# Four stages on one core: key and value products of 64 rows, two more shifts on GpSimd, and router tables unpacked earlier

### What is the reference?

```python
x = x + tanh(g_xattn[0]) * local_attention(layernorm(x), ctx)      # 16 batches of 64 channels, T = 512, 8 heads, window 16
x = x + tanh(g_ffn[0])   * (layernorm(x) @ W_base.T + b_base + top-2-of-8 low-rank experts of rank 16)
x = x + tanh(g_xattn[1]) * rotary_attention(layernorm(x), ctx)     # 32 query heads, 8 key heads, d_k = 128
x = x + tanh(g_ffn[1])   * (silu(h @ Wg) * (h @ Wu)) @ Wd          # h = layernorm(x), 4-bit weights unpacked in the kernel
```

### What does the change do?

- Keys and values of a tile: instead of one product of 128 rows for both batches' keys and one for their values, one product of 64 rows for each batch, whose 128 columns are keys and values together. The weights `wkv` hold `[Wk, Wv]` twice, above each other; `packed` is 128 columns shorter. ScalarE copies keys and values with 64 partitions at a time, four copies instead of two, from one half of the partitions to the other where need be. The keys' copies wait for both products; the values' copies stand behind the two `high_half` of the step. The first tile's products both stand ahead of the first `queries`.
- Shifts: VectorE takes (0, 1), (2, 3), (8 to 11), (12, 13) in four pieces, GpSimd (4 to 7) and (14, 15) in two; GpSimd's second stands behind its two low halves, VectorE's second behind the softmax. The waits that counted parts count pieces.
- Low-rank stage: the second set of zeros, the tables and `row_indices` stand ahead of the wait for the logits. The rows are normalised by ScalarE, with `shift = -mean * rstd` from VectorE.
- Gate and up: the turn of the last row stands ahead of the second product.

```diff
-        DVE_PARTS = (0, 2, 3)
-        POOL_PART = 1
+        DVE_PIECES = ((0, 2), (2, 2), (8, 4), (12, 2))
+        POOL_PIECES = ((4, 4), (14, 2))
...
                 if s >= 1:
                     low_half(i, 0)
                     low_half(i, 1)
+                if s < NT:
+                    if s >= 1:
+                        pool.wait_ge(prod_used, 2 * s)
+                    products(pool, q[:, :], s, POOL_PIECES[1]).then_inc(pool_prod_ready, 1)
...
             def keys(i):
 
-                act.wait_ge(kv_done, 2 * i + 1)
+                act.wait_ge(kv_done, 2 * i + 2)
...
-                act.activation(kpad[:, i % 2, PAD_L:PAD_L + D], RING[0], ACT.Identity, bias=bias[:, 1:2])\
-                   .then_inc(kv_ready, 1)
+                for b in range(BT):
+                    last = act.activation(kpad[b * C:(b + 1) * C, i % 2, PAD_L:PAD_L + D], RING[b][0:C, :], ACT.Identity,
+                                          bias=bias[0:C, 1:2])
+                last.then_inc(kv_ready, 1)
...
                 if s + 1 < NT:
                     keys(s + 1)
-                    values(s + 1)
                 if 1 <= s <= NT:
                     high_half(i, 0)
                     high_half(i, 1)
+                if s + 1 < NT:
+                    values(s + 1)
...
-                for j in only:
-                    pe.matmul(RING[j - 1], w4[:, j, :], ctxt[:, i, :], start=True, stop=True).then_inc(kv_done, 1)
+                for b in range(BT):
+                    rows = slice(b * C, (b + 1) * C)
+                    pe.matmul(RING[b], views["wkv"][rows, :], ctxt[rows, i, :], start=True, stop=True).then_inc(kv_done, 1)
...
                     if half == 0:
-                        pe.wait_ge(prod_ready, len(DVE_PARTS) * i + 1)
-                        pe.wait_ge(pool_prod_ready, i + 1)
+                        pe.wait_ge(prod_ready, len(DVE_PIECES) * i + 2)
+                        pe.wait_ge(pool_prod_ready, len(POOL_PIECES) * i + 1)
                     else:
-                        pe.wait_ge(prod_ready, len(DVE_PARTS) * (i + 1))
+                        pe.wait_ge(prod_ready, len(DVE_PIECES) * (i + 1))
+                        pe.wait_ge(pool_prod_ready, len(POOL_PIECES) * (i + 1))
...
-            keys_values(0, only=(1,))
+            keys_values(0)
             queries(0)
-            keys_values(0, only=(2,))
```

and in the low-rank stage and gate and up:

```diff
-            for i in range(LORA_ROWS):
-                act.wait_ge(out_done, i + 1)
-                norm_high(act, g, n2, XT2, i)
+            def rows_normalised(i):
+                act.wait_ge(shift_ready, i + 1)
+                if i >= 2:
+                    act.wait_ge(n2["xt_done"], i - 1)
+                act.activation(xn[:, i % 2, :], x[:, i, :], ACT.Identity, scale=g["rstd"][:, i:i + 1],
+                               bias=shift[:, i:i + 1]).then_inc(n2["xn_ready"], 1)
+
+            for i in range(LORA_ROWS + 1):
+                if i < LORA_ROWS:
+                    rows_normalised(i)
+                if i >= 1:
+                    act.wait_ge(out_done, i)
+                    norm_high(act, g, n2, XT2, i - 1)
...
             unpack_zeros(dve, g, slice(0, 2 * GK), INTER)
+            link(unpack_zeros(dve, g, slice(DOWN_ROW, DOWN_ROW + GD), D))
+            tables_of_zeros(dve, g)
+            row_indices(dve, g, link)
             dve.wait_ge(lg_done, 1)
...
-            link(unpack_zeros(dve, g, slice(DOWN_ROW, DOWN_ROW + GD), D))
-            tables_of_zeros(dve, g)
             weighted_hidden(0)
             for i in range(NT):
                 add(i)
                 if 0 <= i - 1 < LORA_ROWS:
                     dve.wait_ge(rstd_ready, i)
-                    norm_rows(dve, g, n2, xn, i - 1)
+                    dve.scalar_tensor_tensor(shift[:, i - 1:i], g["mv"][:, i - 1, 0:1], -1.0, g["rstd"][:, i - 1:i],
+                                             ALU.mult, ALU.mult).then_inc(shift_ready, 1)
...
                 if i == 1:
                     weighted_hidden(1)
-                    row_indices(dve, g, link)
...
             gate_up_products(pe, g, 1, 0, 0)
             norm_turn(pe, g, n, xn, XT, EARLY + 1)
+            norm_turn(pe, g, n, xn, XT, EARLY + 2)
             gate_up_products(pe, g, 1, 0, 1)
-            norm_turn(pe, g, n, xn, XT, EARLY + 2)
```

More of the change, by code:

```diff
@@ L331, in windowed_attention, with products @@
         PARTS = WIN // GW
-        DVE_PARTS = (0, 2, 3)
-        POOL_PART = 1
+        DVE_PIECES = ((0, 2), (2, 2), (8, 4), (12, 2))
+        POOL_PIECES = ((4, 4), (14, 2))
         HEADS_AT = {5: (1, 0), 8: (1, 1)}
-        def products(eng, qv, i, part):
-            w0 = GW * part
+        def products(eng, qv, i, piece):
+            w0, count = piece
             k0 = kpad[:, i % 2, w0:w0 + D]
-            windows = bass.AP(k0.tensor, k0.offset, [list(k0.ap[0]), [1, GW], [1, D]])
-            return eng.tensor_tensor(prod[:, w0:w0 + GW, :], qv.unsqueeze(1).broadcast_to([P, GW, D]), windows, ALU.mult)
+            windows = bass.AP(k0.tensor, k0.offset, [list(k0.ap[0]), [1, count], [1, D]])
+            return eng.tensor_tensor(prod[:, w0:w0 + count, :], qv.unsqueeze(1).broadcast_to([P, count, D]), windows, ALU.mult)
         def half_windows(h):
@@ L400, in _ @@
                         pool.wait_ge(prod_used, 2 * s - 1)
[L401 removed]
+                    products(pool, q[:, :], s, POOL_PIECES[0]).then_inc(pool_prod_ready, 1)
                 if s == NT:
@@ L448, in values @@
                     act.wait_ge(r_ready, WIN * (i - 2))
-                act.activation(vpad[:, i % 3, PAD_L:PAD_L + D], RING[1], ACT.Identity, bias=bias[:, 2:3])\
-                   .then_inc(kv_ready, 1)
+                for b in range(BT):
+                    last = act.activation(vpad[b * C:(b + 1) * C, i % 3, PAD_L:PAD_L + D], RING[b][C:2 * C, :], ACT.Identity,
+                                          bias=bias[C:2 * C, 2:3])
+                last.then_inc(kv_ready, 1)
             def queries(i):
@@ L506, in _ @@
             act.activation(spread[:, :, :], spread_f[:, :, :], ACT.Copy).then_inc(spread_ready, 1)
-            act.activation(wo_gated[:, :], w4[:, 3, :], ACT.Copy, scale=gate[:, 0:1]).then_inc(gate_ready, 1)
+            act.activation(wo_gated[:, :], views["wo"], ACT.Copy, scale=gate[:, 0:1]).then_inc(gate_ready, 1)
             for s in range(NT + 2):
@@ L577, in normalise, with part_of_products @@
                                   ALU.subtract, ALU.mult).then_inc(xn_ready, 1)
-            def part_of_products(i, part):
-                if part == 0:
+            def part_of_products(i, number):
+                piece = DVE_PIECES[number]
+                if number == 0:
                     dve.wait_ge(q_ready, 2 * i + 2)
@@ L583, in part_of_products @@
                 if i >= 1:
-                    dve.wait_ge(prod_used, 2 * (i - 1) + part // 2 + 1)
-                products(dve, QB, i, part).then_inc(prod_ready, 1)
+                    dve.wait_ge(prod_used, 2 * (i - 1) + piece[0] // HALFW + 1)
+                products(dve, QB, i, piece).then_inc(prod_ready, 1)
             def next_variances(first, last):
@@ L2266 @@
     gates = _np.broadcast_to(_np.concatenate([i["g_xattn"], i["g_ffn"]]), (P, 4))
-    arrays["W4"] = _np.concatenate([block_diagonal(i["L0_xattn_W" + n]) for n in "qkvo"] + [bias, gates], axis=1)
+    wkv = _np.concatenate([i["L0_xattn_Wk"].T, i["L0_xattn_Wv"].T], axis=1)
+    arrays["W4"] = _np.concatenate([block_diagonal(i["L0_xattn_Wq"]), _np.concatenate([wkv] * BT),
+                                    block_diagonal(i["L0_xattn_Wo"]), bias, gates], axis=1)
     for n in "qkvo":
```

28 lines of the change are left out of this document (15 added, 13 removed).

### What does the profiler show before the change?

The page is one execution under the profiler, slowest core; times in us unless marked ns, Lnnn a source line. Parts: engine busy times, 40 slices in busy tenths (PEclk is TensorE's granted clock), DMA queues, the critical chain, the costliest instruction groups (busy, mean ns, idle before and its releaser), DMA issues. The chain is left out here.

```text
span 1048.6 us, 13770 instructions
## 1 busy us (share of the span) xinstructions
PE 1001.5 (96%) x4712; PEld 723.6 (69%) x4712; DVE 683.5 (65%) x1079; ACT 438.9 (42%) x1263; POOL 548.6 (52%) x392
## 2 busy tenths in 40 slices
PE   5899999898799999999999999999999989999998
PEld 2444444455577777778777777777778767888787
DVE  7999999847876767666667677765556553322223
ACT  4344443341245555454455465544544532221131
POOL 5676777644677666676577677752341211222021
PEclk9899999998999999999999999999999999999999
DMA  8000000012215433342344354310120005110002
GB/s 288 1 1 1 1 1 1 0 43 79 69 62 162 126 97 109 120 142 92 102 132 131 123 178 156 118 54 26 51 61 1 1 1 180 49 41 16 1 1 80
DMA packets 60532, 75.93 MB, mean 72 GB/s; under 512 B 8012, under 2 KB 43636, under 8 KB 60456
## 3 DMA queue, kind: packets, MB, share of 16 engines
q1 hardware_dynamic: 56176, 57.75, 17.3%
q0 software_dynamic: 4144, 17.04, 5.4%
q10 hardware_dynamic: 144, 0.27, 0.1%
HBM read 64.37 MB, written 10.68 MB: 72 GB/s over the span
## 5 line engine op out<-in xcount | busy, mean ns | idle before, releaser
L859 PE MATMUL ps<-xh,wqh 128*128 128x512 f32 (+1 forms) x432 | 175.3, 406 | 1.7 <-DVE xl L851 1.4
L861 PE MATMUL ps<-xh,wql 128*128 128x512 f32 (+1 forms) x432 | 169.3, 392 | 0.0
L860 PE MATMUL ps<-xl,wqh 128*128 128x512 f32 (+1 forms) x432 | 168.3, 390 | 0.0
L1551 POOL TENSOR_TENSOR shared<-shared 128x512 f32<-128x512 f32 x64 | 87.1, 1361 | 136.4 <-DVE shared L1712 135.7
L1627 ACT ACTIVATE c_xn<-c_xn,c_mn 128x64 f32<-128x64 f32 x256 | 85.9, 337 | 90.4 <-DVE c_mn L1726 90.4
L859 PE MATMUL ps<-woh,oh 128*128 128x512 f32 x256 | 103.4, 404 | 4.3 <-DVE ol L1738 4.3
L1710 DVE TENSOR_TENSOR shared<-ps,cs 128x512 f32<-128x512 f32 x80 | 55.2, 690 | 72.0 <-PE ps L861 70.1
L860 PE MATMUL ps<-wol,oh 128*128 128x512 f32 x256 | 101.5, 396 | 0.0
L861 PE MATMUL ps<-woh,ol 128*128 128x512 f32 x256 | 101.3, 396 | 0.0
L859 PEld LDWEIGHTS ps<-xh,wqh 128*128 128x128 f32 (+1 forms) x432 | 80.7, 187 | 26.7 <-issue 10.0
L422 POOL TENSOR_TENSOR r<-r 128x1024 f32<-128x1024 f32 x32 | 76.3, 2383 | 40.1 <-DVE r L661 39.2
(11 more groups left out here) (187 smaller groups left out, 2158.1 us busy)
## 6 DMA issues: line engine op xcount, KB each, us to landing
stage<-in_wq SPq DMA_DIRECT2D x16, 512.0 KB
stage<-in_wo SPq DMA_DIRECT2D x16, 512.0 KB
w_wide<-dq SPq DMA_DIRECT2D x32, 172.0 KB, 2.7
stage<-w_wide SPq DMA_DIRECT2D x20, 256.0 KB, 3.1
qraw<-in_gate_qweight SPq DMA_DIRECT2D x16, 172.0 KB
qraw<-in_up_qweight SPq DMA_DIRECT2D x16, 172.0 KB
qraw<-in_down_qweight SPq DMA_DIRECT2D x10, 256.0 KB
w_down<-dq SPq DMA_DIRECT2D x10, 256.0 KB, 2.4
```

Source lines behind the costliest of these rows:

```text
L859: pe.matmul(dst, lh, rh, start=(first and c == 0), stop=False)
L860: pe.matmul(dst, lh, rl, start=False, stop=False)
L861: last = pe.matmul(dst, ll, rh, start=False, stop=(final and c == chunks - 1))
L1551: pool.tensor_tensor(qT[:, h * TPH:(h + 1) * TPH, :, p - 1, :], turn(ra), turn(rb), ALU.add)\
```

### How fast was the old version?

| what | value |
|---|---|
| median of 3 runs | 1049.38 us (1047.78 to 1050.95) |
| the profiled execution | 1050.37 us, its span 1048.6 us |
| TensorE busy | 1001.5 us (96%) |
| VectorE busy | 683.5 us (65%) |
| GpSimd busy | 548.6 us (52%) |
| ScalarE busy | 438.9 us (42%) |
| mean granted TensorE clock | 0.988 of full |

### What did the forecast say?

TensorE was taken to bound the kernel, with VectorE close in local attention and TensorE waiting in the low-rank stage. Savings 3.7 + 6.2 + 1.4 = 11.3 off the profiled 1050.37, less 1.0 for the runs' median, gave 1038.1 us, range 1033 to 1044.

### Did it help?

The edit saved 1.0% of the run time.

The change takes the median from 1048.64 us (4 runs, 1047.78 to 1050.95) to **1038.43 us** (4 runs, 1037.82 to 1039.49): recorded ratio 0.9896, 95% interval 0.9875 to 0.9916 (the two medians divided give 0.9903). I had forecast 1038.1, range 1033 to 1044. The profiled execution took 1038.87 with a span of 1036.8, beside 1050.37 and 1048.6.

A forecast was written before the change was run, and what follows sets the result against it.

The forecast's parts named there:

- What bounds the rounds: Local attention: TensorE's path ends last, VectorE 0.46 us before it, so a saving on VectorE alone gains nothing.
- (a): Local attention rounds gain nothing: halves do not overlap or the first reduction waits for GpSimd's second piece; 1041.4 us, chance 0.16.
- (d): Local attention rounds: TensorE's clock stays at 1.2 GHz, about +9 us per round; 1056 from two rounds on, chance 0.04.
- The price of the pair: Key and value products: two overlapping 64-row products take 1.06 us instead of 1.72; by the skill's drain rule they save 0.54.
- the round gives 0.66: Five local attention rounds: TensorE's path is 0.66 us shorter in each, 3.3 us in all.
- The thin margins: Rounds: about 0.1 us stall on the exponential; the second piece ends near 98.9, TensorE reaches the first reduction at 99.23.
- the start gives about 0: Start of the kernel: no gain, since the first reduction waits for GpSimd's second piece and `queries(0)` runs behind both key products.
- The low-rank stage: Zeros, tables, indices moved earlier and ScalarE's normalisation cut TensorE's waits and slow passes from 11.9 to 5.7: 6.2 us saved.
- (b): Low-rank stage: VectorE slips between GpSimd's operations, so the router's chain starts where it did; 1033.3 us, chance 0.10.
- the rows' 5.05: Low-rank stage: TensorE's waits for rows, 4.4 us for `xl` and 0.65 for a normalised row; 0.9 was to remain.
- Rival (c): Low-rank stage gives back its gain through a long half clock and rows behind GpSimd's backlog, giving 1; 1043.3 us, chance 0.12.
- The gate: Gate and up: the last turn moves ahead of a 2.9 us product, so the wait of 1.41 goes, saving 1.4 us.

The follow-up runs named there:

- p2_only: The kernel before with only the shifts changed: VectorE multiplies ten windows, GpSimd six, products stay at 128 rows; median 1048.92 us, ratio 0.9996.
- wbl_split: The changed kernel with GpSimd's one low-part subtraction of 2048 columns cut into four of 512; median 1037.96 us, ratio 0.9887.
- after_again: The changed kernel run once more, unaltered, for a second profile; median 1040.83 us, ratio 0.9913 against the kernel before.
- the first four experiments: The kernel before with, one at a time, the pairs, the shifts, the earlier low-rank order, ScalarE's normalisation: 1049.43, 1048.92, 1044.41, 1048.36 us.

### Why was the prediction right, and where it was not?

- **What bounds the rounds.** Right: `p2_only` gains nothing in a round, and VectorE's wait takes all of it. Rivals (a) and (d) as I put them, a round without gain and a low clock within the rounds, fall: the round is 0.47 shorter, and from 60 to 90 us the clock is 1.00.
- **The price of the pair.** 1.06 measured as predicted. The step "the round gives 0.66" failed all the same, by 0.2 in each of five rounds: I took the change of form (0.2) from a row in which the pair's own length holds it, and left out what it does to the instructions around. It cost 0.11 at entry and 0.11 behind. The Trainium skill's rule (TensorEngine Tiling (Array Packing), Key Properties), by which I had 0.54, was nearer than my row; the trace has 0.47.
- **The thin margins.** Neither came up. VectorE's second piece (the first of three from 96.55, 1.2 long) ended some 0.5 before the first reduction (98.20), and the stall on the exponential was within 0.1.
- **The start.** The step "the start gives about 0" failed. I looked at what waits for what and missed that the first products also bear on when TensorE gets fast. Rival (d) named the right cause at the wrong place. It cost 0.3 to 3.8 us, on average 2.2, and took back the 2.35 that the rounds had won. What decides between early and late from one execution to the next stays open.
- **The low-rank stage.** Forecast 6.2; 7.2 in the profile, 6.3 with as much half clock as before. The mechanism came as worked out: operations are held, the router's chain starts late (17.85, measured 18.36), and the wait for `hwT` is gone. The Trainium skill (SBUF — State Buffer, Who interferes with whom) says that the pair of ports is held for the whole instruction; the trace agrees: one small operation stands through GpSimd's 4.63. Rival (b), VectorE slipping in between, falls. Not as worked out was how many are held: I had five of the eight get by, three held, then both tables held; two get by, five are held and the tables run free. The start of the chain hardly changed by that, as `wbl_split` shows. The wait for `wx` was 5.2 instead of 3.2 because the router's products ran at full clock, so TensorE was free sooner; at half clock it is 3.5.
- **Luck in that stage's sum.** That it was right to 0.1 is terms that cancelled. The first expert product starts 249.27 - 217.94 = 31.33 behind the stage's start in `after_again`, and 29.87 before, where I had said that it would not move: besides the longer wait, the slow passes behind the wait cost 2.5 (5.79 from the transposes to the experts, and 3.25 for the same passes before) and not 1.6. Against that, of the rows' 5.05 I had left 0.9, and the list of waits shows none of them any more. Rival (c) falls.
- **The gate.** 1.4 forecast, 1.6 measured to the third product. From the first turn of the gate to the end the five profiles with the gate as before take 182.0 us and the nine with the changed one 180.2 to 180.3.
- **The sum.** In the profiled execution the local attention gave 4.2 where I had 3.7, but only 2.3 of it is the change at like clock (rounds 2.35 and 0.31, start +0.36); the rest is half clock that fell elsewhere. The number was right with two failed steps in the local attention (0.66 per round; the start) and with cancelling terms in the low-rank stage. It had luck in its base as well: I took 11.3 off 1049.4, while the medians beside each other are 10.2 apart in the first set of runs and 7.5 in the second (1048.28 and 1040.83).

### What carries over to other kernels?

Look in the trace for VectorE operations that end each time with a GpSimd instruction, and move those out of GpSimd's runs altogether: sixteen unpackings cost 2.5 us beside an idle GpSimd and 12.7 beside a busy one, and cutting one GpSimd instruction into four shorter ones won nothing. A cheaper form on TensorE has to be priced from one neighbour's start to the next but one, and at the start of a program by what it does to the clock. Where a few us of half clock come and go by chance, compare stages with as much half clock in them, and take an edit's worth from there.

### What did the runs show of the hardware?

- The gap on TensorE in the first round cost twice, the second time behind it: busy 0.99 of 7 us, then the clock at 1.2 GHz for 6.8 us (27.6 to 34.4) and 1.75 us lost; with unread products in the gap, nothing.
- The stretches at half clock are not the same from run to run. The 31 runs of the kernel before beside the first four experiments go from 1047.2 to 1054.0; those with a mean clock of 0.993 are at 1047.2 to 1048.3, those at 0.987 and below at 1051.1 to 1054.0. This scatter is over half of what the change gives.
- At the start of these kernels passes run at half speed until about 10 us where TensorE worked on from 4.9 to 10.1, and until 17 to 27 us where it paused at 8.8; a filler in that pause gave one early start (21.34) and one late one (26.22).
- A pair of 64-row products costs its neighbours 0.11 on each side beside its own length.
- A 10x64 `TENSOR_SCALAR` on int32 (0.22 by itself) that met a GpSimd subtraction of 4.63 us took 4.68; `MAX8` of 128x8 and the reciprocal of 128x64 were not held.
